# Last block of a convolution and feed-forward kernel: x read early, rows in another order, mean and gamma in one operation

## What was changed

In the last block alone:

- x of rows 1, 2 and 3 is loaded by SyncE after the third weight group of the block, into `xn` and the two halves of `slab`, which the last convolution has released; row 0 keeps `xr`. GpSimd adds beta to all four in the order 0, 2, 1, 3.
- VectorE takes each row inside `down_phase`, right behind the take that ends it: rows 0 and 2 at the fourth takes, rows 1 and 3 at the fifth. Half of row 3's statistics come ahead of its last take.
- The row becomes (row - mean) * gamma in one scalar_tensor_tensor, then row * scale + (x + beta) in another. ScalarE computes only the roots.
- Row 3 is finished and stored in two halves of 512, one store of each in SyncE's queue and one in ScalarE's.

```diff
+        last_x = [xr, xn] + [arena.view(SLAB + 4096 * k, F32, L) for k in range(2)]
...
+        LAST_ORDER = (0, 2, 1, 3)
...
+        def store_last(eng, half, j):
+            eng.wait_ge(z_added, 4 * (BLOCKS - 1) + 4 + half)
+            cols = slice(512 * half, 512 * half + 512)
+            eng.dma_start(pair_rows(out, PAIRS - 1, j)[:, cols],
+                          rows[64 * j:64 * j + 64, 1, 1, cols]).then_inc(out_stored[3], 16)
...
+            def load_last():
+                sp.wait_ge(x_lo, PAIRS - 1)
+                sp.wait_ge(convolved, 2 * PAIRS)
+                for r in range(1, 4):
+                    load_x_pair(sp, x, last_x[r], 4 * (BLOCKS - 1) + r, last_in[r - 1])
...
                 for gi in range(GROUPS):
                     load_weights(B, gi)
+                    if B == BLOCKS - 1 and gi == 2:
+                        load_last()
...
-            for r in range(4):
-                store_row(BLOCKS - 1, r)
-                if r < 3:
-                    load_residual(BLOCKS - 1, r + 1)
+            for n, r in enumerate(LAST_ORDER[:3]):
+                sp.wait_ge(z_added, 4 * (BLOCKS - 1) + n + 1)
+                for j in range(2):
+                    sp.dma_start(pair_rows(out, 4 * (BLOCKS - 1) + r, j),
+                                 rows[j * B_:j * B_ + B_, r // 2, r % 2, :]).then_inc(out_stored[r], 16)
+            for half in range(2):
+                store_last(sp, half, 0)
...
-            for r in range(4):
-                residual(BLOCKS - 1, r)
+            pool.wait_ge(xr_in, 32 * (PAIRS - 3))
+            for r in LAST_ORDER:
+                if r:
+                    pool.wait_ge(last_in[r - 1], 32)
+                for k in range(4):
+                    cols = slice(256 * k, 256 * k + 256)
+                    pool.tensor_tensor(last_x[r][:, cols], last_x[r][:, cols], beta[:, cols], ALU.add).then_inc(xb_done, 1)
...
-            for r in range(4):
-                root(BLOCKS - 1, r)
-                norm(BLOCKS - 1, r)
+            for n in range(4):
+                root(BLOCKS - 1, n)
+            for half in range(2):
+                store_last(act, half, 1)
...
+            def last_stats(r, k):
+                half = r % 2
+                dve.wait_ge(d_ev, 10 * (BLOCKS - 1) + ((8, 4) if half else (6, 6))[k] + r // 2 + 1)
+                link(dve.bn_stats(stats[:, k, :], rows[:, r // 2, half, k * 512:k * 512 + 512]))
+
+            def last_row(n):
+                r, done = LAST_ORDER[n], 4 * (BLOCKS - 1) + n
+                g, half = r // 2, r % 2
+                row = rows[:, g, half, :]
...
+                last_stats(r, 0)
+                if r < 3:
+                    last_stats(r, 1)
+                carry_wait()
+                link(dve.bn_aggr(mv[:, :], stats[:, :, :]))
+                dve.tensor_tensor(ln[:, 0:1], mv[:, 1:2], theta[:, 4 * (BLOCKS - 1) + r:4 * (BLOCKS - 1) + r + 1],
+                                  ALU.add).then_inc(stats_ready, 1)
+                link(dve.scalar_tensor_tensor(out=row, in0=row, scalar=mv[:, 0:1], in1=gamma, op0=ALU.subtract,
+                                              op1=ALU.mult))
+                dve.wait_ge(root_done, done + 1)
+                link(dve.reciprocal(ln[:, 2:3], ln[:, 1:2]))
...
+                tt(ln[:, 4:5], ln[:, 2:3], ln[:, 3:4], ALU.mult)
+                dve.wait_ge(xb_done, 4 * done + 4)
+                for cols in (slice(0, 512), slice(512, L)) if r == 3 else (slice(0, L),):
+                    dve.scalar_tensor_tensor(out=row[:, cols], in0=row[:, cols], scalar=ln[:, 4:5], in1=last_x[r][:, cols],
+                                             op0=ALU.mult, op1=ALU.add).then_inc(z_added, 1)
...
                             if h == done + 2 * g:
                                 down_take(B, g, k)
+                                if B == BLOCKS - 1 and k >= 3:
+                                    last_row(2 * (k - 3) + g)
+                                if B == BLOCKS - 1 and k == 4 and g == 0:
+                                    last_stats(3, 1)
...
-            for r in range(4):
-                row_stats(BLOCKS - 1, r)
-                row_scale(BLOCKS - 1, r)
-                row_add(BLOCKS - 1, r)
```

More of the change, by code:

```diff
@@ L777, in main @@
         xr_in, ln_in = sems("xr_in", "ln_in")
+        last_in = [sem(f"last_in{k}") for k in range(1, 4)]
         dve_c, act_c = sems("dve_chain_m", "act_chain_m")
@@ L1036, in _ @@
                             load_residual(B - 1 + (r + 1) // 4, (r + 1) % 4)
-            for r in range(4):
-                store_row(BLOCKS - 1, r)
-                if r < 3:
-                    load_residual(BLOCKS - 1, r + 1)
+            for n, r in enumerate(LAST_ORDER[:3]):
[5 more added lines that the diff above has]
+                store_last(sp, half, 0)
             for k in range(4):
-                sp.wait_ge(out_stored[k], 32 * BLOCKS)
+                sp.wait_ge(out_stored[k], 32 * BLOCKS + (32 if k == 3 else 0))
         @block.gpsimd
@@ L1874, in _ @@
             B_ = 64
+            def last_stats(r, k):
[6 more added lines that the diff above has]
+                row = rows[:, g, half, :]
+                if n == 0:
+                    dve.wait_ge(z_done, done)
+                dve.wait_ge(d_act, 4 * (BLOCKS - 1) + (1 if half else 3) + g)
+                last_stats(r, 0)
[9 more added lines that the diff above has]
+                link(dve.reciprocal(ln[:, 2:3], ln[:, 1:2]))
+                link(dve.scalar_tensor_tensor(out=ln[:, 3:4], in0=ln[:, 0:1], scalar=ln[:, 2:3], in1=ln[:, 2:3],
+                                              op0=ALU.mult, op1=ALU.mult))
+                link(dve.tensor_scalar(ln[:, 3:4], ln[:, 3:4], -0.5, 1.5, ALU.mult, ALU.add))
+                tt(ln[:, 4:5], ln[:, 2:3], ln[:, 3:4], ALU.mult)
[3 more added lines that the diff above has]
+                                             op0=ALU.mult, op1=ALU.add).then_inc(z_added, 1)
             def down_phase(B):
```

## What the kernel has to compute

```python
h = jax.nn.relu(jnp.einsum('bsh,hi->bsi', hidden_states, up_w)) ** 2
shared_out = jnp.einsum('bsi,ih->bsh', h, down_w)
routed_out = jnp.einsum('bsl,lh->bsh', moe_out, fc2_w)
return _layernorm(shared_out + routed_out, ln_gamma, ln_beta)
...
def _layernorm(x, gamma, beta):
    mu = jnp.mean(x, axis=-1, keepdims=True)
    var = jnp.var(x, axis=-1, keepdims=True)
    return (x - mu) * jax.lax.rsqrt(var + LN_EPS) * gamma + beta
...
x = x + _L0_ffn_ref(_L0_cond_ref(x, itok_B_8_3872, ...), ...)
```

## Where the time went without the edit

| | |
|---|---|
| median of 3 runs | 2022.82 us (2015.66 to 2027.95) |
| the profiled execution's own time | 2020.65 us |
| its span | 2018.8 us |
| TensorE busy | 1821.4 us (90%) |
| VectorE busy | 1223.4 us (61%) |
| ScalarE busy | 693.4 us (34%) |
| GpSimd busy | 275.9 us (14%) |
| mean granted TensorE clock | 0.963 of full speed |

### Its profile

One profiled execution on the slowest core, in us unless ns is written; L12 is line 12 of the kernel. 1 busy time (PEld: TensorE's weight loads), 2 busy tenths in 40 slices (PEclk: granted clock), 3 DMA queues, 4 the chain that ended last, 5 costly groups with the idle time before them and its releaser, 6 DMA issues. The chain is left out here.

```text
span 2018.8 us, 31726 instructions
## 1 busy us (share of the span) xinstructions
PE 1821.4 (90%) x13418; PEld 1232.1 (61%) x13418; DVE 1223.4 (61%) x2015; ACT 693.4 (34%) x822; POOL 275.9 (14%) x218
## 2 busy tenths in 40 slices
PE   7558867899999998999999999999999999999991
PEld 3436853448855785558755785568655885578640
DVE  7697977656843585437833695448843684358404
ACT  4453654223522244213522243214421253224301
POOL 0021000100311121110211121110211031111101
PEclk9778988999999999999999999999999999999996
DMA  9646679777766566656765677557664676646642
GB/s 285 213 163 218 220 233 304 242 263 285 236 210 203 204 237 226 200 176 235 230 200 183 231 243 236 177 191 244 227 196 174 227 239 214 208 183 226 249 157 73
DMA packets 121054, 437.13 MB, mean 217 GB/s; under 512 B 13776, under 2 KB 40464, under 8 KB 94032
## 3 DMA queue, kind: packets, MB, share of 16 engines
q1 hardware_dynamic: 95840, 385.45, 55.2%
q10 hardware_dynamic: 24944, 49.52, 10.0%
q0 software_dynamic: 128, 0.13, 0.0%
HBM read 381.29 MB, written 53.77 MB: 216 GB/s over the span
## 5 line engine op out<-in xcount | busy, mean ns | idle before, releaser
L1569 PE MATMUL banks<-arena 128*128 128x512 f16 x3360 | 757.7, 382 | 28.0 <-DMA arena<-weight_stream 28.0
L1537 PE MATMUL banks<-arena 128*128 128x256 f16 x5880 | 651.0, 273 | 22.7 <-DVE arena L1758 20.0
L1537 PEld LDWEIGHTS banks<-arena 128*128 128x128 f16 x5880 | 573.5, 98 | 97.7 <-DVE arena L1758 16.8
L1569 PEld LDWEIGHTS banks<-arena 128*128 128x128 f16 x3360 | 323.3, 98 | 396.5 <-DMA arena<-weight_stream 28.6
L1075 POOL TENSOR_TENSOR arena<-arena 128x256 f32<-128x256 f32 x128 | 137.7, 1106 | 677.8 <-DMA arena<-in_x 655.2
L1871 DVE TENSOR_TENSOR arena<-banks,arena 128x512 f32<-128x512 f32 x80 | 55.2, 690 | 285.3 <-PE banks L1569 285.3
L1802 DVE TENSOR_TENSOR arena<-arena 128x768 f16<-128x768 f32 (+1 forms) x160 | 194.0, 1253 | 15.3 <-ACT arena L1270 8.3
L1758 DVE TENSOR_TENSOR arena<-banks,arena 128x512 f32<-128x512 f32 x175 | 120.7, 690 | 97.9 <-PE banks L1537 92.5
L1440 PE MATMUL wide_bank<-arena 128*128 128x512 f16 (+7 forms) x1344 | 173.8, 286 | 2.3 <-ACT arena L1116 2.1
L1440 PEld LDWEIGHTS wide_bank<-arena 128*128 128x128 f16 x1344 | 117.8, 98 | 70.3 <-ACT arena L1116 2.6
L1054 POOL TENSOR_TENSOR arena<-arena 128x512 f16<-128x512 f32 (+1 forms) x34 | 57.3, 1688 | 683.1 <-ACT arena L1151 337.9
(11 more groups left out here) (228 smaller groups left out, 1503.4 us busy)
## 6 DMA issues: line engine op xcount, KB each, us to landing
arena<-weight_stream SPq DMA_DIRECT2D x210, 1280.0 KB, 6.1
arena<-k_padded ACTq DMA_DIRECT2D x64, 512.0 KB, 6.1
arena<-in_x SPq DMA_DIRECT2D x68, 256.0 KB, 5.1
arena<-in_L_ffn_down_w SPq DMA_DIRECT2D x16, 1024.0 KB, 6.8
out<-arena SPq DMA_DIRECT2D x64, 256.0 KB, 3.5
arena<-in_x ACTq DMA_DIRECT2D x60, 256.0 KB, 7.1
weight_stream<-arena SPq DMA_DIRECT2D x30, 512.0 KB, 3.6
arena<-in_L_ffn_up_w SPq DMA_DIRECT2D x26, 512.0 KB, 7.4
```

What stands on the lines that cost most here:

```text
L1537: ins = pe.matmul(o, wt[:, a, k, :], ops[:, A_OP[i], m, k, :], start=(i < 3 and k == j == 0), stop=(k == 3 and j == 2), skip_group_check=True)
L1569: ins = pe.matmul(o, hops[:, u, A_OP[i], a, g * P:g * P + P], wt[:, m, :], start=(i < 3 and u == n == 0), stop=(u == UNITS - 1 and n == 2) ...
```

## A guess before measuring

TensorE's last second product was taken as the bound, ending at 1976.2 us; 9.3 us behind it gave 1985.5 against 2018.8, 33.3 saved, less 0.5 given back. Predicted 1990 us, range 1982 to 1997.

## Measured

Faster: a run takes 1.7% less time than it did.

| | before | after |
|---|---|---|
| median | 2021.47 us (2015.66 to 2027.95, 4 runs) | 1986.82 us (1986.09 to 1995.56, 4 runs) |
| span of the profiled execution (own time) | 2018.8 us (2020.65) | 1984.3 us (1986.09) |
| end of TensorE's last matmul | 1976.2 us | 1975.2 us |
| from there to the end, "the tail" | 42.6 us | 9.1 us |

The ratio is 0.983, 95% interval 0.9805 to 0.9855: 1.7% faster, 34.7 us between the medians. The tail accounts for 33.5 us of the 34.5 between the two spans; the other 1.0 lies ahead of the last block.

What follows compares the result with a forecast made beforehand.

Steps and rivals of the forecast that it cites:

- TensorE's product bounds the last block: Last second product: its 420 matmuls run without a gap and end at 1976.2 us, with 42.6 us of rows behind.
- a row costs VectorE about 6.0 us with its take: Rows 0 and 2 in the product: take 0.7, statistics 1.4, small operations 1.4, two full-row operations 1.25 each.
- the row with half of the last row's statistics costs 6.7: Row 1 with half of row 3's statistics, ahead of the last take: 6.7 us, take some 0.3 us late.
- the joint operation: VectorE's scalar_tensor_tensor in a row: priced at no more than a tensor_tensor, from 690 ns for 512; adds 1.24 us in row 3.
- 4.05 us lie between the last take's start and the last operation: Row 3 behind TensorE's end: 3.99 us before, less 0.71 and 0.2, plus 1.24 of which 0.27 hides under the root.
- The two halves of that operation: Row 3's last operation, split in two: 0.7 us each, bringing the 4.05 us to 5.5.
- the store at 3.5: Row 3's store, one issue in each of two queues for half the bytes: 3.5 us, against 4.15 before.
- The sum of 9.3 us: Behind TensorE's end at 1976.2: 5.5 to the last operation's end, 3.5 store, 0.3 late take; end at 1985.5.
- 0.5 us would be given back in the product: Second-thought cost for x loads and GpSimd's additions moved among the products: 0.5 us off the 33.3 us saved.
- The way to a slower time: Six early transfers hold up weights by 17 us, 16 additions hold VectorE up by 18: 2025 us; chance of slower 0.01.
- The 5.8 us that it reckoned for a load: Early x loads in SyncE's queue: three loads of 5.8 us make the 17 us by which weights might be held up.
- The strongest rival: Experiments' theory B: x's 8.9 us round trip held rows up; early loads alone cut the tail 26.6 us; no chance given.

## Afterwards

### Why the prediction was right, and the steps of it that missed

The main cause of the gain is that three of the last four rows are now normalised while TensorE still works on the second product, and that they are cheap enough to fit between two takes (VectorE's additions of a PSUM bank to a row, which TensorE allows every 6.47 us there). The time from TensorE's last matmul to the end fell from 42.6 to 9.1 us, 33.5 us, of a change of 34.7 between the medians (2021.5 to 1986.8 us). With the rows put back behind the product and all else of the change kept, 24.8 us stood there: taken from the whole change, the place costs 15.7 us, the largest part.

The 33.5 us can be laid out in a row of kernels. Loading x of the last three rows early, with nothing else changed, took the time behind TensorE's end from 42.6 to 32.6 us (10.0). The cheaper row (mean and gamma in one operation, the scale and x in another), with the last row finished and stored in halves from two queues, took it to 24.8 (7.8; the timelines show 7.5 of it: 1.7 for each of four rows, 6.87 to 5.17 us, and 0.7 for the halves and the second queue). The place in the product took it to 9.1 (15.7).

The parts also lean on each other. Taken back one at a time from the whole change, they cost 15.7 us (the rows' place in the product), 13.1 (the early loads of x), 5.8 (mean and gamma in one operation), 5.2 (the order 0, 2, 1, 3) and 0.7 (the last row's halves and second queue), 40.5 in all and not 33.5. Each of these is one profiled execution.

Point by point:

- That TensorE's product bounds the last block and would not be disturbed: right. From the block's first matmul to its last it took 187.2 us before and after, and the product itself 90.66 in both.
- That a row costs VectorE about 6.0 us with its take and so fits into the 6.47 between two takes, and that the row with half of the last row's statistics costs 6.7 and makes the last take 0.3 us late: 6.08, 6.69 (a take begun at 1968.77 and, with nothing idle between, the next at 1975.46) and 0.2 us were measured (6.7 against 6.47 makes 0.2 already, and 0.3 was rounded up). That the limit is real showed when ScalarE normalised the row and gamma was multiplied in by an operation of its own again: at 7.7 us a row the takes fell behind by 1.2 us each, and the end by 5.8.
- That the joint operation, (row - mean) * gamma, costs no more than a plain tensor_tensor of the same size: slightly wrong. It took 1.28 us where tensor_tensor took 1.23; the price had been inferred from an operation of 512 elements that read PSUM. The Trainium skill, VectorE: DVE Perf Modes, section "The TRN2 errata — SBUF-src ops pay a fixed extra latency per instruction", gives (N + 151) / 0.96 ns for a tensor_tensor in fp32, by which an estimate for 1024 elements is 1224 ns. The trace agrees for tensor_tensor (1226 ns mean behind the product of the kernel before); for the scalar_tensor_tensor with its scalar in SBUF it shows 1280 ns.
- That 4.05 us lie between the last take's start and the last operation: right, 4.04 (1975.46 to 1979.50). The two halves of that operation were put at 1.4 and took 1.41, the store at 3.5 and took 3.4. The sum of 9.3 us behind TensorE's end came out as 9.1.
- That 0.5 us would be given back in the product for x loads and additions moved there: wrong, nothing was. The six transfers were issued in 3.7 us while the DMA rate rose from 213 to 242 GB/s, and TensorE lost nothing. Of GpSimd's 16 additions there, four stood at that place before as well; the last ended at 1902.9 us, and VectorE had nothing to do from 1894.1 us until its next take at 1904.0. The way to a slower time, weights held up by 17 us and VectorE by 18, found no counterpart in any run. The 5.8 us that it reckoned for a load stands in no row. It is what 1.6 of issuing and 4.2 of transfer make if they are added, but they overlap: behind the product of the kernel before, a load took 4.8 us from its first issue at 1985.22 to its landing at 1990.03.
- The time of 1990 us was 3.2 above the measured 1986.8. Of that, 0.5 is the term above and 0.2 the late take and store; 1.4 is the median of before, which fell from 2022.8 with three runs to 2021.5 with a fourth. The rest, about 1.1, is TensorE's end, which came 1.0 us earlier in the profiled execution and was already that much earlier in block 6, where the two kernels do the same. That the whole time came so near is in part luck: TensorE's end scatters by 11 us over eight profiles, and that of the kernel after is the earliest of them. What the working got right is the 9.1 us behind it.

The strongest rival, that the trip of x to the core held the rows up and its early load was the gain, was put to the chip from both sides: the early loads alone saved 10.0 us, and the whole change without them still saved 20.4 (42.6 to 22.2). The trip of x, its load and GpSimd's addition of beta, took 8.9 us, but all except 3.34 of it ran beside the next row's work.

### What to carry to other kernels

Look for work behind the last matmul that can start earlier: each finished piece in the idle time between the last accumulations, in the order in which they end. Compare its whole cost on the engine, the accumulation with it, with the spacing of those accumulations. In this kernel a piece below the spacing (6.1 us against 6.47) was free, one just above it (6.7) cost the excess of 0.2, and with every piece above it (7.7) the excess added up over the pieces. A load that such work needs must already be there: inside the product, a missing one cost 13.1 us where it was worth 10.0 behind it.

### What the runs showed of the hardware

- The whole operation with two SBUF tensors and a scalar from SBUF took 1280 ns for 1024 elements of fp32, against 1226 for tensor_tensor. Halved, it took 1.41 us for the two, 0.13 more than whole.
- A store of half the bytes did not land in half the time: 3.1 us from issue to landing for 256 KB, 2.3 (SyncE's queue) and 2.7 us (ScalarE's) for 128 KB, by the DMA view of the kernel after. The Trainium skill, DMA: Bandwidth & Descriptors, section "Anatomy of one DMA — SWDGE (gpsimd) path", fits about 2.0 us of fixed cost and bytes / 436e3 us for GpSimd's queue, by which estimates are 2.6 and 2.3 us. The trace agrees with a cost that is mostly fixed, on two other queues. The halves and the second queue together were worth 0.7 us; how much of it the smaller stores gave, and how much the earlier start of the first half, was not separated.
- GpSimd's addition of 128 x 256 took 722 ns behind the product and 1.1 us on average over the kernel before; the 16 of the last block, 12 of them moved there by the change, took 875 ns each on average in the kernel after. VectorE's operations were longer beside such additions: its pair of 128 x 1024 took 2.35 us with GpSimd idle and 2.89 with GpSimd at work. The DMA engines do not explain it: they were as busy beside a pair at 930.78 us that also took 2.35 (share 1.04) as beside the one at 1892.21 (share 0.99). The timelines of the kernel before and then of the kernel after:

```profile
1817.52 2.35 DVE L1802 TENSOR_TENSOR arena<-arena 128x1024 f16<-128x1024 f32 x2
...
1890.90 4.78 POOL L1075 TENSOR_TENSOR arena<-arena 128x256 f32<-128x256 f32 x4 [14.63 <-DMA arena<-in_x]
...
1892.21 2.89 DVE L1802 TENSOR_TENSOR arena<-arena 128x1024 f16<-128x1024 f32 x2 [1.19 <-ACT arena L1270]
```

```profile
1889.46 10.67 POOL L1124 TENSOR_TENSOR arena<-arena 128x256 f32<-128x256 f32 x12 [14.21 <-DMA arena<-in_x]
...
1891.19 2.89 DVE L1833 TENSOR_TENSOR arena<-arena 128x1024 f16<-128x1024 f32 x2 [1.20 <-ACT arena L1300]
```

In the last block that pair ran beside GpSimd's additions in both kernels, so the moved ones added nothing to it; most of them ran while VectorE waited for the first take.

- TensorE's end moved between 1975.2 and 1986.3 us over the eight profiles, though the code up to the last block is the same in all. Most of it is there early: ScalarE's first root of a row comes at 462.8 us in the kernel after and at 475.7 in the one with mean and gamma apart, 12.9 us later, against 11.1 at TensorE's end. The granted clock from 300 to 400 us was 0.88 and 0.81 in these two, a mean of stretches at 2.4 GHz (1.00) and at 1.2 GHz (0.50), and TensorE was busy for 76.3 and 68.6 us of the same stretch:

```profile
300.00:400.00 100.00, 76.25 (x421) 38.16 (x422) 67.25 (x87) 36.77 (x37) 12.64 (x5) 0.88 0.87 279
```

```profile
300.00:400.00 100.00, 68.64 (x355) 33.07 (x356) 70.22 (x90) 39.72 (x41) 11.81 (x5) 0.81 0.82 259
```

Whether the lower clock made the start later or a later start the lower clock was not tried. For a change at the end of this kernel it means that single times are worth less than the tail read from a profile.
